# A chunked RWKV block: row tiles of 64 for each head in place of placed copies of r, a compact state, and a new order of the recurrence's step

## The chip, the cores and the metric

One core of a Trainium2 chip runs the whole program. The metric is device time in microseconds (us) of one execution; lower is better. The engines are TensorE (PE, with its weight loads PEld), VectorE (DVE), ScalarE (ACT), GpSimd (POOL) and SyncE (SP), which here only issues transfers (DMA). They work each in its own order and wait for one another on semaphores. TensorE writes to PSUM, which has 8 banks of 512 float32 values in each of 128 partitions.

## What is computed

The block takes 4096 tokens of 1024 channels through a layer norm, a token-mixing attention with 16 heads of 64 channels, a second layer norm and a product with eight summed matrices. The part at issue is the recurrence of each head and what follows it:

```
def step(S, inputs):
    r_t, k_t, v_t, w_t = inputs
    kv = k_t[..., :, None] * v_t[..., None, :]
    out_t = jnp.einsum('bhn,bhnm->bhm', r_t, u[None, :, :, None] * kv + S)
    S = kv + w_t[..., :, None] * S
    return (S, out_t)
...
out = (out - mean) * jax.lax.rsqrt(var + EPS)
out = out.reshape(Bq, Tq, Cq) * ln_gamma + ln_beta
out = out * g
return jnp.einsum('bta,ca->btc', out, W_o)
```

All data are float32; the projections run as three products of split operands.

## The kernel before

Four phases run one after the other: the front (mixing), the streams (r, k, v, g by large products), the recurrence and the last product. Only `recurrence_phase` is changed.

The recurrence handles 32 chunks of 128 tokens. Within a chunk the decayed products of r and k are built in seven levels (0 to 6): a level pairs neighbouring runs of tokens, 1, 2, 4, ... 64 long. Channels lie on the partitions, two heads (64 channels each) in one block of 128, eight blocks (`CB`). For a level TensorE multiplies the left halves of k with the right halves of r (`level`, the bank `ps_a`). Then POOL multiplies the left halves of k by the decay of the run to their right (`scale_k`, L1090), and DVE the right halves of r by the decay to their left (`scale_r`, L1140); the next level reads the results.

Two heads share the 128 rows of a block and must not mix. So ACT copies r into `rbd` before each level, each head's 64 rows to its own columns, with zeros elsewhere (`place_r`, L1276, two copies a level; two buffers). A level then takes 32 products (levels 0 to 4), 16 (level 5) or 8 (level 6) over all 128 rows. On the chip a float32 product is two matmuls and two weight loads; a transpose or a product of the split operands is one of each.

The other work of a step `i` belongs to earlier chunks, and each engine has it in an order written out by hand in its `body`. On TensorE: the diagonal's sums (`bonus_sums`, `turn_sums`), the state's addition (`state_part`), the outputs of chunk i-1 (`outputs`: r times the state, L1492, and the chunk's own products `at` times v, L1497), transposes of the normed output (`turn_norm`) and of k (`turn_k`), and the projection with W_o of chunk i-4 (`project`, 48 matmuls of 512 columns, cut into portions by `PORTIONS`). DVE copies the levels out of PSUM (`copy_level`) and updates the state (`add_state`, L1173, 16 instructions of 64x64, because the state is kept as a 128x128 square of two diagonal blocks). ACT does the squares, the norm's scaling, `spread_near` and the copies into `at` and `kt`.

`steps` writes out steps 0 to 5 and the last steps one by one, and runs the 24 steps between as a hardware loop of 12 turns with two steps each. SP issues the loads of w and k (`load_kw`), of r and v (`load_rv`), of g and x, and the stores, waiting before each until its buffer is free.

```
PORTIONS = {0: (0, range(12)), 2: (0, range(12, 24)), 4: (1, range(8)), 5: (1, range(8, 16)),
            6: (1, range(16, 24))}
```

Of the kernel before, what the change touches and what calls it, by code (L numbers as in the profile page):

```python
# [871 lines left out]
def recurrence_phase(nc, rT, kT, wT, gT, v, faaaa, gamma, beta, ident_dram, mask_dram, x, w_o, x1_dram):  # L872
# [5 lines left out]

    with ExitStack() as ctx:
# [17 lines left out]
        rbd = sb("rbd", [P, 2, CB, 2 * HALF])  # L897
# [7 lines left out]
        state = sb("state", [P, 2, CB, P])  # L905
# [6 lines left out]
        split_load, split_high, split_low, w_low = load_split(nc, ctx, phase, [(w_o, wo_hi, wo_lo)], SLOTS=2)  # L912
        ps_a = [ps(f"a{n}", [P, 512]) for n in range(4)]
        ps_o = [ps(f"o{n}", [P, 512]) for n in range(2)]
# [4 lines left out]
        rv_loaded = [sem(f"rv_loaded{n}") for n in range(2)]  # L919
# [3 lines left out]
        passed = sem("passed")  # L923
# [6 lines left out]
        o_done = sig("o_done", 2)  # L930
# [8 lines left out]
        n_done = sig("n_done", 2)  # L939
        s_added = sig("s_added")  # L940
# [5 lines left out]
        rbd_done = sig("rbd_done", LEVELS)  # L946
# [10 lines left out]
        N_ZEROED = 5  # L957
# [41 lines left out]
        def weight_pieces(i):  # L999

            return range(2 * i, 2 * i + 2) if isinstance(i, int) and 2 * i < CB else ()
# [3 lines left out]
        SUMS, TURNED, UPPER, KEYS = 0, 5, 7, 10  # L1005

        def level_bank(l):

            return ps_a[(1 + l if l < 4 else UPPER + l - 4) % 4]

        def by_pair(ap):

            return ap.rearrange("p (x o j) r -> p x o j r", o=2, j=2)

        @block.sync
        def _(sp):
# [19 lines left out]
            def load_rv(i, parity, of):  # L1036
                q = (parity + of) % 2
                cols = bass.ds((i + of) * CHUNK, CHUNK)
                sp.dma_start(rb[:, q], rT[:, :, cols]).then_inc(rv_loaded[q], 16)
                sp.dma_start(vb[:, q], v[cols, :]).then_inc(rv_loaded[q], 16)  # L1040

            load_kw(0, 0, 0)
            load_rv(0, 0, 0)

            def body(i, pair, parity):
                if has(i, -1):
# [5 lines left out]
                split_load(sp, weight_pieces(i))  # L1052
                if has(i, 5):
                    sp.wait_ge(x1_done.sem, x1_done.now(i - 5))
                    sp.dma_start(x1_dram[bass.ds((i - 5) * CHUNK, CHUNK), :], xb[:, 1 - parity]
                                 ).then_inc(stored.sem, 16)
                if has(i, -1):

                    sp.wait_ge(o_done.sem, o_done.now(i - 1))
                    sp.wait_ge(s_done.sem, s_done.now(i - 1))  # L1060
                    load_rv(i, parity, 1)
                if has(i, 2):

                    sp.wait_ge(y_done.sem, old(y_done, i, 3))
                    sp.dma_start(gb[:], gT[:, :, bass.ds((i - 2) * CHUNK, CHUNK)]).then_inc(g_loaded, 16)
                if has(i, 3):
                    sp.wait_ge(stored.sem, old(stored, i, 5))
                    sp.dma_start(xb[:, 1 - parity], x[bass.ds((i - 3) * CHUNK, CHUNK), :]
                                 ).then_inc(x_loaded[1 - parity], 16)

# [28 lines left out]
        def _(dve):  # L1099
            for s in (p_done, cp_done, diag_done, r_done, rk_done, gn, n_done, s_added, y_done, ylo_done, x1_done):  # L1100
                s.grant(dve)
            for tile in (rbd, state, bonus, near):
                dve.memset(tile[:], 0.0).then_inc(zeroed, 1)
# [3 lines left out]
            def block_decays(i, pair, parity, of):  # L1107
# [4 lines left out]
                dve.wait_ge(s_added.sem, old(s_added, i, 2 - of))  # L1112
                dve.wait_ge(r_done.sem, old(r_done, i, 2 - of))
                for l in range(LEVELS):
# [6 lines left out]
            def products(i, pair, parity, of):  # L1121
# [3 lines left out]
                dve.wait_ge(rv_loaded[q], 32 * (use_of(pair, parity, of) + 1))  # L1125

# [3 lines left out]
            def scale_r(i, parity, l):  # L1130

                dve.wait_ge(rbd_done.sem, rbd_done.now(i, l))
# [9 lines left out]
            def copy_level(i, l):  # L1142
# [10 lines left out]
                src = level_bank(l)[:, :H * QUAD // 2].rearrange("p (h n s) -> p h n s", h=H, s=1 << l)  # L1153
# [10 lines left out]

            def add_state(i, parity):

                dve.wait_ge(s_done.sem, s_done.now(i - 1))
                dve.wait_ge(s_added.sem, old(s_added, i, 2))
                dve.wait_ge(o_done.sem, old(o_done, i, 2))
# [7 lines left out]
                added.then_inc(s_added.sem, 1)  # L1177
# [10 lines left out]
            def normed(i):  # L1188
# [7 lines left out]
                for n in range(2):  # L1196
                    dst = heads(nrm[:, 512 * n:512 * n + 512])
                    dve.tensor_tensor(dst, heads(ps_o[n][:]), by(grs[:, H // 2 * n:H // 2 * n + H // 2], dst.shape),
                                      ALU.mult).then_inc(n_done.sem, 1)

            def gate(i):

                dve.wait_ge(yt_done.sem, yt_done.now(i - 3))
                dve.wait_ge(g_loaded, 16 * (i - 2))
# [15 lines left out]
            block_decays(0, 0, 0, 0)  # L1220
            products(0, 0, 0, 0)
            scale_r(0, 0, 0)

            def body(i, pair, parity):
                for l in range(LEVELS):
                    if l == 0 and has(i, 2):
                        normed(i)
                    if has(i) and l + 1 < LEVELS:
                        scale_r(i, parity, l + 1)
                    if l == 3 and has(i, 4):  # L1230
                        add_input(i, pair, parity, 0)
                    if has(i) and l < LOW:
                        copy_level(i, l)
                    if l == 2 and has(i):
                        copy_diagonal(i)
                    if l == 2 and has(i, 1):
                        add_state(i, parity)
                    if l == 3 and has(i, 3):
                        gate(i)
                    if l == 4 and has(i, 3):  # L1240
                        y_low(i, parity)
                    if l == 5 and has(i) and has(i, -1):
                        block_decays(i, pair, parity, 1)
                    if l == 6 and has(i, 1):
                        head_variances(i)
                    if l == 6 and has(i) and has(i, -1):
                        products(i, pair, parity, 1)
                    if l == 6 and has(i, 4):
                        add_input(i, pair, parity, 1)
                    if l == 6 and has(i) and has(i, -1):  # L1250
                        scale_r(i + 1, 1 - parity, 0)
# [5 lines left out]
        def _(act):  # L1257
            for s in (d_copied, rbd_done, near_done, wide_done, sq_done, rooted, yt_done, yhi_done, kt_copied):
# [3 lines left out]

            def place_r(i, parity, l):

                if l:
                    act.wait_ge(r_done.sem, r_done.now(i, l - 1))

                if l >= 2:
                    act.wait_ge(a_done.sem, a_done.now(i, l - 2))
                else:  # L1270
                    act.wait_ge(a_done.sem, a_done.now(i - 1, LEVELS - 2 + l))
# [5 lines left out]
                placed.then_inc(rbd_done.sem, 1)  # L1277

            def place_first(i, pair, parity, of):
                q = (parity + of) % 2  # L1280
                act.wait_ge(rv_loaded[q], 32 * (use_of(pair, parity, of) + 1))
                place_r(i + of, q, 0)

            def copy_sums(i):
# [3 lines left out]
                act.copy(turned[:], ps_a[SUMS][:, :CHUNK]).then_inc(d_copied.sem, 1)  # L1288

            def copy_turned(i):  # L1290
# [3 lines left out]
                src = ps_a[SUMS][:, CHUNK:CHUNK + P].rearrange("p (j r) -> p j r", j=GB)  # L1294
                for half in range(2):
                    copied = act.copy(dsb[:, H // 2 * half:H // 2 * half + H // 2].rearrange("p (j m) -> p j m", m=2),
                                      src[:, :, 2 * half:2 * half + 2])
# [12 lines left out]
            def copy_fifth(i, parity):  # L1310
                act.wait_ge(a_done.sem, a_done.now(i, 5))
                act.wait_ge(o_done.sem, old(o_done, i, 2))
                for k in range(2):
# [564 lines left out]
```

## Time and profile before

| | us |
|---|---|
| median of three runs | 3747.94 |
| lowest and highest | 3741.09, 3750.32 |
| profiled execution | 3743.32 |
| its span, first to last instruction | 3741.5 |

The recurrence takes the stretch from about 1992 to 3318 us of the span: steps 0 to 5 until 2197 us, the loop until 3182 us, then the last two chunks and the drain. In the views, "x" counts instructions, a bracket at a row's end is the idle time of the engine just before and the instruction that ended it, and "issue" means that the engine waited for nothing that the profile shows. Matmuls overlap, so a stretch of them is read from the start of its first row to the start of the row behind it.

### The profile page before, as it was taken

The numbers are of one execution on the slowest core, as the hardware profiler recorded it, in microseconds if no ns is written. First come the engines' busy times: TensorE is split into PE (matmuls) and PEld (weight loads), VectorE is DVE, ScalarE is ACT, GpSimd is POOL, SyncE is SP. The second block draws the span as 40 slices with busy tenths as digits, with TensorE's granted clock in tenths as the row PEclk, the third lists the DMA queues.
The fourth block names the chain that finished last, engine by engine and source line by source line (L and its number), as shares of the span: only waits on it lengthen the run. The fifth ranks groups of instructions, "written<-read, shape, count | busy, mean of one in ns | idle before, by whom it ended". The sixth has DMA issues, their size and how long they took to land. (4 is left out here: it accounts for less than half of the span.)

```text
span 3741.5 us, 75323 instructions
## 1 busy us (share of the span) xinstructions
PE 3202.9 (86%) x29024; PEld 2389.9 (64%) x29024; DVE 1940.9 (52%) x2994; ACT 1295.5 (35%) x2293; POOL 971.2 (26%) x685
## 2 busy tenths in 40 slices
PE   6999599999999999789994677767777777859999
PEld 2222288888888888668883455555555555648887
DVE  6764355565556445455425665555555555533332
ACT  3553322222223222122214554554455445522221
POOL 1110143433434334234312222212222222101221
PEclk9998599999999999899996799888989988989999
DMA  6543443353335333333314332332233232232221
GB/s 197 165 140 103 140 155 119 124 170 121 126 121 171 123 119 122 113 119 122 122 57 118 97 98 83 102 97 81 81 103 93 85 95 89 74 120 84 90 90 68
DMA packets 332864, 420.74 MB, mean 112 GB/s; under 512 B 32792, under 2 KB 198040, under 8 KB 332600
## 3 DMA queue, kind: packets, MB, share of 16 engines
q1 hardware_dynamic: 332600, 416.80, 34.7%
q8 instruction: 217, 3.56, 0.4%
q14 instruction: 47, 0.39, 0.0%
HBM read 270.43 MB, written 144.71 MB: 111 GB/s over the span
## 5 line engine op out<-in xcount | busy, mean ns | idle before, releaser
L694 POOL TENSOR_TENSOR p_xx<-p_h 128x512 f32<-128x512 f32 x256 | 392.3, 1533 | 1043.6 <-DVE p_prod L746 875.7
L855 PE MATMUL p_out<-p_hi,p_whi 128*128 128x512 f32 x1536 | 604.1, 393 | 5.3 <-DVE p_wlo L733 5.3
L855 PE MATMUL p_out<-p_lo,p_whi 128*128 128x512 f32 x1536 | 605.3, 394 | 0.0
L855 PE MATMUL p_out<-p_hi,p_wlo 128*128 128x512 f32 x1536 | 604.2, 393 | 0.0
L746 DVE SCALAR_TENSOR_TENSOR p_prod<-p_mix,p_maa,p_xx 128x512 f32<-128x512 f32 x256 | 192.0, 750 | 629.3 <-issue 463.9
L807 ACT ACTIVATE p_stage<-p_out 128x512 f32<-128x512 f32 x256 | 153.1, 598 | 775.4 <-PE p_out L855 775.4
L1090 POOL TENSOR_TENSOR r_kb<-r_kb,r_decays 128x512 f32<-128x512 f32 x192 | 222.4, 1158 | 725.2 <-PE r_a L1455 420.6
L1140 DVE TENSOR_TENSOR r_rb<-r_rb,r_decays 128x512 f32<-128x512 f32 x192 | 143.4, 747 | 469.2 <-ACT r_rbd L1276 468.1
L738 DVE TENSOR_TENSOR p_lo<-p_xf,p_hi 128x512 fp32r<-128x512 f32 x256 | 365.0, 1434 | 0.2
L855 PEld LDWEIGHTS p_out<-p_hi,p_whi 128*128 128x128 f32 x1536 | 291.9, 190 | 69.4 <-issue 5.8
L855 PEld LDWEIGHTS p_out<-p_hi,p_wlo 128*128 128x128 f32 x1536 | 291.4, 190 | 64.8
L855 PEld LDWEIGHTS p_out<-p_lo,p_whi 128*128 128x128 f32 x1536 | 291.6, 190 | 62.6
L1276 ACT COPY r_rbd<-r_rb 64x512 f32<-64x512 f32 x448 | 281.7, 629 | 66.0 <-DVE r_rb L1140 38.3
L799 ACT CAST p_hi<-p_xf 128x512 fp32r<-128x512 f32 x256 | 159.1, 622 | 324.5 <-DVE p_xf L751 324.5
L1546 PE MATMUL r_w<-r_wohi,r_yhi 128*128 128x512 f32 x512 | 233.5, 456 | 34.9 <-DVE r_xb L1218 31.0
L1546 PE MATMUL r_w<-r_wolo,r_yhi 128*128 128x512 f32 x512 | 226.7, 443 | 0.0
L1546 PE MATMUL r_w<-r_wohi,r_ylo 128*128 128x512 f32 x512 | 226.2, 442 | 0.0
L855 PE MATMUL p_out<-p_whi,p_hi 128*128 128x512 f32 x512 | 201.5, 394 | 13.9 <-DVE p_lo L738 13.8
L1812 PE MATMUL o_f<-o_wfhi,o_hhi 128*128 128x512 f32 x512 | 205.1, 401 | 0.0
L1814 PE MATMUL o_f<-o_wfhi,o_hlo 128*128 128x512 f32 x512 | 202.5, 395 | 0.0
L1813 PE MATMUL o_f<-o_wflo,o_hhi 128*128 128x512 f32 x512 | 202.4, 395 | 0.0
L855 PE MATMUL p_out<-p_whi,p_lo 128*128 128x512 f32 x512 | 201.2, 393 | 0.0
(137 smaller groups left out, 5271.5 us busy)
## 6 DMA issues: line engine op xcount, KB each, us to landing
p_h<-hT SPq DMA_DIRECT2D x256, 256.5 KB, 2.9
p_factor<-in_factors SPq DMA_DIRECT2D x128, 256.0 KB, 2.8
n_x<-in_hidden SPq DMA_DIRECT2D x32, 512.0 KB, 6.0
hT<-n_h SPq DMA_DIRECT2D x64, 256.0 KB, 2.9
wT<-n_stage SPq DMA_DIRECT2D x64, 256.0 KB, 2.1
kT<-p_stage SPq DMA_DIRECT2D x64, 256.0 KB, 2.1
rT<-p_stage SPq DMA_DIRECT2D x64, 256.0 KB, 2.1
gT<-p_stage SPq DMA_DIRECT2D x64, 256.0 KB, 2.1
```

Of the source, the lines that this page charges most:

```text
L694: pool.tensor_tensor(xx[:, b % 2, :], h[:, b, 0:WIN], h[:, b, 1:WIN + 1], ALU.subtract).then_inc(xx_ready.sem, 1)
L738: dve.tensor_tensor(lo[:, parity, b, :], xf[:, b % 2, :], hi[:, parity, b, :].bitcast(F32), ALU.subtract).then_inc(lo_ready.sem, 1)
L746: dve.scalar_tensor_tensor(prod[:, b % 2, :], ps_mix[b % 2][:], maas[:, s, b:b + 1], xx[:, b % 2, :], ALU.add, ALU.mult).then_inc(prod_rea ...
L799: act.copy(hi[:, parity, b, :], xf[:, b % 2, :]).then_inc(hi_ready.sem, 1)
L807: act.activation(stage[:, b % 4, :], ps_out[b % 4][:], function).then_inc(copied.sem, 1)
L855: mm = pe.matmul(ps_out[n % 4][:], left, right, start=b == 0 and xs is hi and ws is w_hi, stop=b == CB - 1 and xs is lo)
L1090: pool.tensor_tensor(left, left, by(right_decay, left.shape), ALU.mult).then_inc(k_done.sem, 1)
L1276: placed = act.copy(dst.rearrange("p b (n s) -> p b n s", s=1 << l), right)
L1546: mm = pe.matmul(ps_w[:], left[:, parity, b, :], right[:, b, cols], start=n == 0, stop=n == 3 * CB - 1)
L1812: pe.matmul(ps_f[g][:], h_hi[:, parity, b, :], wf_hi[:, b, cols], start=b == 0, stop=False)
L1813: pe.matmul(ps_f[g][:], h_hi[:, parity, b, :], wf_lo[:, b, cols], start=False, stop=False)
L1814: mm = pe.matmul(ps_f[g][:], h_lo[:, parity, b, :], wf_hi[:, b, cols], start=False, stop=b == CB - 1)
```

## The change

Each head becomes a tile of 64 rows. A level multiplies `kb[rows]` with `rb[rows]` for the rows of one head, straight from r, and each of the two heads of a block writes to its own PSUM bank (`ps_a` is now two pairs of banks, `ps_o` one pair). `rbd` and `place_r` are gone; `scale_r(l)` now waits for level l itself, and level l+1 for both `scale_k(l)` and `scale_r(l)`. The products double in number: 64 for levels 0 to 4, 32 for level 5, 16 for level 6, with half the rows and half the columns each.

The state is kept as 64 columns for each head. r times the state becomes 16 products of 64 rows and 64 columns in place of 8 of 128 and 128, grouped ahead of the `at` products. On DVE the state's update becomes two instructions, `decay_state` and `add_state`.

The order is rewritten on all engines. The k transposes of chunk i move to level 0 of step i+1, `state_part` moves behind level 4, the first half of the projection runs a step earlier (chunk i-3 behind levels 5 and 6) and the second half in the following step's levels 0 to 4. Only four steps of drain are left. r and v are loaded on semaphores of their own. W_o is split in three steps in place of four.

```diff
-        rbd = sb("rbd", [P, 2, CB, 2 * HALF])
-        state = sb("state", [P, 2, CB, P])
+        state = sb("state", [P, 2, CB, HEAD])
-        ps_a = [ps(f"a{n}", [P, 512]) for n in range(4)]
-        ps_o = [ps(f"o{n}", [P, 512]) for n in range(2)]
+        ps_a = [ps(f"a{n}", [P, 2, 512]) for n in range(2)]
+        ps_o = ps("o", [P, 2, 512])
-            for i in range(NCH - 2, NCH + 5):
+            for i in range(NCH - 2, NCH + 4):
...
-                dve.wait_ge(rbd_done.sem, rbd_done.now(i, l))
+                dve.wait_ge(a_done.sem, a_done.now(i, l))
...
-                for b in range(CB):
-                    for j in range(2):
-                        rows = slice(HEAD * j, HEAD * j + HEAD)
-                        added = dve.scalar_tensor_tensor(
-                            state[rows, parity, b, rows], state[rows, 1 - parity, b, rows],
-                            decay_view(1 - parity, LEVELS)[rows, b, :], ps_s[rows, HEAD * b:HEAD * b + HEAD],
-                            ALU.mult, ALU.add)
+                kept = state[:, parity]
+                dve.tensor_tensor(kept, state[:, 1 - parity], by(decay_view(1 - parity, LEVELS)[:, :, 0], kept.shape),
+                                  ALU.mult).then_inc(s_decayed.sem, 1)
...
+                dve.tensor_tensor(kept, kept, ps_s[:].rearrange("p (b m) -> p b m", m=HEAD), ALU.add
+                                  ).then_inc(s_added.sem, 1)
...
-                for j in range(2):
-                    rows = slice(HEAD * j, HEAD * j + HEAD)
-                    right = halves(rb[rows, parity], l)[:, :, :, 1, :]
-                    dst = rbd[rows, (l + parity) % 2, :, HALF * j:HALF * j + HALF]
-                    placed = act.copy(dst.rearrange("p b (n s) -> p b n s", s=1 << l), right)
...
                     pe.wait_ge(k_done.sem, k_done.now(i, l - 1))
-                wait_level_bank(i, l)
-                pe.wait_ge(rbd_done.sem, rbd_done.now(i, l))
+                    pe.wait_ge(r_done.sem, r_done.now(i, l - 1))
+                wait_pair(i, l)
...
-                        for q in range(P // QUAD):
-                            rows = slice(QUAD * q, QUAD * q + QUAD)
-                            mm = pe.matmul(bank[rows, QUAD * b:QUAD * b + QUAD], kb[:, parity, b, rows],
-                                           placed[:, b, :, QUAD // 2 * q:QUAD // 2 * q + QUAD // 2],
-                                           start=True, stop=True)
+                        n = (QUAD // 2) >> l
+                        for j in range(2):
+                            rows = slice(HEAD * j, HEAD * j + HEAD)
+                            for q in range(P // QUAD):
+                                mm = pe.matmul(bank[QUAD * q:QUAD * q + QUAD, j, HEAD * b:HEAD * b + QUAD // 2],
+                                               kb[rows, parity, b, QUAD * q:QUAD * q + QUAD],
+                                               right[rows, b, n * q:n * q + n], start=True, stop=True)
...
-            PORTIONS = {0: (0, range(12)), 2: (0, range(12, 24)), 4: (1, range(8)), 5: (1, range(8, 16)),
-                        6: (1, range(16, 24))}
+            SECOND = {0: range(6), 1: range(6, 8), 2: range(8, 10), 3: range(10, 18), 4: range(18, 24)}
+            FIRST = {5: range(12), 6: range(12, 24)}
```

How the rows stand on TensorE from level 1 on, in step 30, which is written out behind the loop and has the order of the loop's steps. `r_a<-r_rbd,r_kb` is a level, `r_s<-r_vb,r_kt` the state's addition, `r_o` the outputs; an "x" counts products. Before:

```order
L1455 MATMUL r_a<-r_rbd,r_kb 32x32 x32
L1424 MATMUL r_a<-r_ident,r_turned 128x128
L1476 MATMUL r_s<-r_vb,r_kt 64x64 x16
L1492 MATMUL r_o<-r_state,r_rb 128x128
L1497 MATMUL r_o<-r_vb,r_at 32x64 x8
```

After, the same place on TensorE, with the level on r itself:

```order
L1433 MATMUL r_a<-r_rb,r_kb 32x16 x64
L1401 MATMUL r_s<-r_ident,r_turned 128x128
L1478 MATMUL r_o<-r_state,r_rb 128x64 x8
L1483 MATMUL r_o<-r_vb,r_at 32x64 x32
L1527 MATMUL r_w<-r_wohi,r_yhi 128x512
L1527 MATMUL r_w<-r_wolo,r_yhi 128x512
```

The level has twice the products with half the columns, half of the outputs stand together behind it, the state's addition has left this place and two matmuls of the projection have come to it.

On ACT, from the start of step 30 on; `r_rbd<-r_rb` is a placing of r, `r_turned` and `r_dsb` belong to the diagonal, `r_sq` are the squares. Before:

```order
L1343 COPY r_kt<-r_a 128x512 x2
L1288 COPY r_turned<-r_a 128x128
L1276 COPY r_rbd<-r_rb 64x8x64 x2
L1296 COPY r_dsb<-r_a 128x8 x2
L1276 COPY r_rbd<-r_rb 64x8x64 x2
L1349 ACTIVATE r_sq<-r_o 128x512
L1276 COPY r_rbd<-r_rb 64x8x64 x4
L1361 CAST r_yhi<-r_yt 128x1024
```

After, from the start of step 30 on ACT:

```order
L1279 COPY r_turned<-r_s 128x128
L1334 COPY r_kt<-r_a 128x512 x2
L1353 CAST r_yhi<-r_yt 128x1024
L1288 COPY r_dsb<-r_s 128x2x4 x2
L1341 ACTIVATE r_sq<-r_o 128x512 x2
L1325 ACTIVATE r_yt<-r_a,r_bet,r_gam 128x128 x8
```

No copy of r stands on ACT any more; the copies of k come behind the diagonal's, and the cast of y has moved ahead of the squares.

## Rows read from the trace of the kernel before

**Rows 1.** The page's head.
```profile
span 3741.5 us, 75323 instructions
```

**Rows 2.** Windows, two loop turns: stretch; length; busy time (count) by engine; clock; DMA.
```profile
2686.90:2768.60 81.70, 62.65 (x1250) 47.47 (x1250) 46.01 (x92) 40.61 (x82) 18.27 (x14) 0.87 0.30 92
2768.60:2851.90 83.30, 62.46 (x1250) 47.58 (x1250) 46.78 (x92) 40.70 (x84) 17.44 (x14) 0.88 0.29 89
```

**Rows 3.** Waits in one turn, 2686.9 to 2768.6: total us, times, longest.
```profile
DVE r_rb L1140 <- ACT r_rbd L1276: 33.0, 10, 5.6
...
PE r_a L1461 <- ACT r_rbd L1276: 4.3, 2, 2.2
...
PE r_a L1417 <- issue: 4.3, 1, 4.3
...
PE r_a L1417 <- ACT r_at L1325: 3.0, 1, 3.0
```

**Rows 4.** Timeline of TensorE in a loop step: start, duration, engine, line, names, count.
```profile
2736.33 0.76 PE L1455 MATMUL r_a<-r_rbd,r_kb 128*32 128x32 f32 x64
2737.02 0.33 PE L1424 MATMUL r_a<-r_ident,r_turned 128*128 128x128 f32 x1
2737.28 1.15 PE L1476 MATMUL r_s<-r_vb,r_kt 128*64 128x64 f32 x32
2738.36 0.49 PE L1492 MATMUL r_o<-r_state,r_rb 128*128 128x128 f32 x2
2738.78 0.43 PE L1497 MATMUL r_o<-r_vb,r_at 128*32 128x64 f32 x16
2739.14 0.49 PE L1492 MATMUL r_o<-r_state,r_rb 128*128 128x128 f32 x2
...
2743.62 0.50 PE L1546 MATMUL r_w<-r_wohi,r_yhi 128*128 128x512 f32 x1
...
2746.56 0.76 PE L1455 MATMUL r_a<-r_rbd,r_kb 128*32 128x32 f32 x64
...
2748.82 1.09 PE L1516 MATMUL r_a<-r_ident,r_nrm 128*128 128x128 f32 x8
2749.84 0.76 PE L1455 MATMUL r_a<-r_rbd,r_kb 128*32 128x32 f32 x64
...
2755.86 1.08 PE L1461 MATMUL r_a<-r_rbd,r_kb 128*32 128x64 f32 x32 [2.15 <-ACT r_rbd L1276]
```

**Rows 5.** Timelines of TensorE and SP's queue: inside a turn, then at a turn's end.
```profile
2654.19 0.39 PE L1455 MATMUL r_a<-r_rbd,r_kb 128*32 128x32 f32 x21 [2.50 <-issue]
...
2766.66 0.94 SPq L1034 DMA_DIRECT2D r_kb<-kT  x1
...
2768.82 0.63 PE L1417 MATMUL r_a<-r_rk,r_bonus 128*32 128x128 f32 x12 [2.95 <-ACT r_at L1325]
...
2774.29 0.64 PE L1417 MATMUL r_a<-r_rk,r_bonus 128*32 128x128 f32 x4 [4.83 <-issue]
2774.61 1.17 PE L1455 MATMUL r_a<-r_rbd,r_kb 128*32 128x32 f32 x64
```

**Rows 6.** Instruction DMA: packets, MB, share; one turn (2686.88 to 2768.62), then 2742.6 to 2746.1.
```profile
q8 instruction: 12, 0.20, 1.0%
...
q8 instruction: 2, 0.03, 4.1%
```

**Rows 7.** Timelines of ACT, DVE and POOL in loop steps.
```profile
2742.31 1.25 ACT L1276 COPY r_rbd<-r_rb 64x512 f32<-64x512 f32 x2
...
2738.93 0.69 DVE L1140 TENSOR_TENSOR r_rb<-r_rb,r_decays 128x512 f32<-128x512 f32 x1 [3.97 <-ACT r_rbd L1276]
...
2745.42 4.68 DVE L1173 SCALAR_TENSOR_TENSOR r_state<-r_state,r_decays,r_s 64x64 f32<-64x64 f32 x16
...
2776.66 1.35 DVE L1140 TENSOR_TENSOR r_rb<-r_rb,r_decays 128x512 f32<-128x512 f32 x1 [6.08 <-ACT r_rbd L1276]
...
2775.95 1.50 POOL L1090 TENSOR_TENSOR r_kb<-r_kb,r_wb 128x512 f32<-128x512 f32 x1 [13.00 <-PE r_a L1455]
```

More of the change, by code:

```diff
@@ L1218, in add_input @@
                 dve.tensor_tensor(own, ps_w[:], own, ALU.add).then_inc(x1_done.sem, 1)
-            block_decays(0, 0, 0, 0)
+            block_decays(0, 0, 0, 0, range(LEVELS))
             products(0, 0, 0, 0)
-            scale_r(0, 0, 0)
             def body(i, pair, parity):
+                ahead = has(i) and has(i, -1)
                 for l in range(LEVELS):
+                    if l == 0 and has(i, 4):
+                        add_input(i, pair, parity, 0)
+                    if l == 5 and has(i, 4):
+                        add_input(i, pair, parity, 1)
+                    if has(i):
+                        scale_r(i, parity, l)
+                    if has(i) and l < LOW:
+                        copy_level(i, parity, l)
@@ L1246, in body @@
-                    if l == 6 and has(i) and has(i, -1):
+                    if l == 3 and ahead:
+                        block_decays(i, pair, parity, 1, range(2))
+                    if l == 4 and has(i, 1):
+                        head_variances(i)
+                    if l == 5 and has(i, 2):
+                        gate(i)
+                    if l == 5 and has(i, 1):
+                        add_state(i, parity)
+                    if l == 6 and ahead:
                         products(i, pair, parity, 1)
-                    if l == 6 and has(i, 4):
-                        add_input(i, pair, parity, 1)
@@ L1250, in body @@
-                    if l == 6 and has(i) and has(i, -1):
-                        scale_r(i + 1, 1 - parity, 0)
+                    if l == 6 and ahead:
+                        block_decays(i, pair, parity, 1, range(2, LEVELS))
                 split_low(dve, weight_pieces(i))
@@ L1257, in _ @@
         def _(act):
[L1258 removed]
+            for s in (d_copied, near_done, wide_done, sq_done, rooted, yt_done, yhi_done, kt_copied):
                 s.grant(act)
@@ L1476, in state_part, with outputs @@
                         mm = pe.matmul(ps_s[HEAD * j:HEAD * j + HEAD, HEAD * b:HEAD * b + HEAD], kt[:, cols],
-                                       vb[:, parity, cols], start=True, stop=True)
+                                       vb[:, 1 - parity, cols], start=True, stop=True)
                 mm.then_inc(s_done.sem, 1)
-            def outputs(i, parity, quarter):
-                n, second = divmod(quarter, 2)
-                if not second:
-                    pe.wait_ge(n_done.sem, old(n_done, i, 2, n))
+            def outputs(i, pair, parity, half):
+                own = 1 - parity
+                if half == 0:
+                    pe.wait_ge(v_loaded[own], 16 * (use_of(pair, parity, -1) + 1))
+                    pe.wait_ge(n_done.sem, old(n_done, i, 2))
                     pe.wait_ge(r_done.sem, r_done.now(i - 1))
@@ L1489, in outputs @@
                     pe.wait_ge(wide_done.sem, wide_done.now(i - 1))
-                for b in range(2 * quarter, 2 * quarter + 2):
-                    at_col = (b % GB) * P
-                    pe.matmul(ps_o[n][:, at_col:at_col + P], rb[:, parity, b, :], state[:, parity, b, :],
-                              start=True, stop=False)
+                for b in range(GB * half, GB * half + GB):
                     for j in range(2):
-                        head = 2 * b + j
-                        for c in range(0, P, QUAD):
-                            mm = pe.matmul(ps_o[n][c:c + QUAD, at_col + HEAD * j:at_col + HEAD * j + HEAD],
-                                           at[:, parity, head, c:c + QUAD],
-                                           vb[:, parity, head * HEAD:(head + 1) * HEAD], start=False, stop=j == 1)
@@ L1500, in outputs @@
-                if second:
+                        rows = slice(HEAD * j, HEAD * j + HEAD)
+                        pe.matmul(ps_o[:, j, HEAD * b:HEAD * b + HEAD], rb[rows, own, b, :], state[rows, own, b, :],
+                                  start=b == 0, stop=False)
+                for b in range(GB * half, GB * half + GB):
+                    for j in range(2):
+                        for c in range(0, P, QUAD):
+                            mm = pe.matmul(ps_o[c:c + QUAD, j, HEAD * b:HEAD * b + HEAD],
+                                           at[:, own, CB * j + b, c:c + QUAD],
+                                           vb[:, own, P * b + HEAD * j:P * b + HEAD * j + HEAD],
+                                           start=False, stop=b == CB - 1)
@@ L1534, in project @@
-            def project(i, parity, g, some):
+                    pe.wait_ge(cp_done.sem, cp_done.now(i, 2))
+                else:
+                    pe.wait_ge(wide_done.sem, wide_done.now(NCH - 1))
+                    pe.wait_ge(kt_copied.sem, kt_copied.now(NCH - 1))
+                    pe.wait_ge(yt_done.sem, yt_done.now(i - 3))
+                for b in range(CB):
+                    mm = pe.transpose(pair_of(parity, TURNED)[:, b // GB, (b % GB) * P:(b % GB + 1) * P],
+                                      nrm[:, b * P:(b + 1) * P], ident[:])
+                    if b % GB == GB - 1:
+                        mm.then_inc(nt_done.sem, 1)
@@ new lines, in turn_keys, with project @@
+            def turn_keys(i, parity):
+                pe.wait_ge(wide_done.sem, wide_done.now(i - 1))
+                pe.wait_ge(k_done.sem, k_done.now(i - 1))
+                for b in range(CB):
+                    mm = pe.transpose(pair_of(parity, KEYS)[:, b // GB, (b % GB) * P:(b % GB + 1) * P],
+                                      kb[:, 1 - parity, b, :], ident[:])
+                    if b % GB == GB - 1:
+                        mm.then_inc(kt_done.sem, 1)
+            def project(chunk, own, g, some):
```

306 lines of the change are left out of this document (132 added, 174 removed).

## The prediction

> **What bounds the kernel now.** I read the windows of two loop turns first: a turn is two steps, 81.7 and 83.3 us [rows 2], so a step takes 41.25 us on average, and 24 of the 32 steps lie in the loop. TensorE is the busiest engine there, 62.65 of 81.7 us; DVE has 46.0, ACT 40.6 and POOL 18.3, so no other engine can be the bound as a whole. TensorE's own 19 us of idle time a turn are what to explain, and the waits of one turn name them [rows 3]: level 5 for ACT's placing of r (4.3), the first work of a turn for ACT's copies (3.0) and for "issue" (4.3). DVE waits still more, 33.0 us a turn, for the same placing; it has no need to hurry, so that costs little. The timeline then shows how a step is filled [rows 4]: between level 1 and level 3 no gap stands, and TensorE does the level, the state's addition, the outputs and the projection back to back; gaps stand where it has too little to do between two levels, as before level 5 (2.15 us).
>
> The "issue" waits need a view of their own [rows 5]. At a turn's end TensorE does 12 of the 16 matmuls of the diagonal's sums, stands still for 4.83 us with nothing to wait for, and does the other 4. The same happens inside a turn, in the middle of a level (2.50 us, behind 43 of its 64 matmuls). The instruction queue explains both: in that turn it brings 12 packets, 0.20 MB, so about 16.7 KB each [rows 6], while TensorE runs 1250 matmuls and 1250 weight loads [rows 2]. Two of the 12 belong to the turn's end, where the jump breaks a packet off, so I take 250 matmuls and loads to a packet. Where TensorE uses them fast, two packets start within a window of 3.5 us [rows 6]. So a packet is not free: it can cost 3.5 us, and 5.5 from the start of the 12 to the start of the 4 at the turn's end, where 1 MB of w and k had been asked for 2 us earlier [rows 5]. The Trainium skill (Runtime: NRT & Kernel Launch, Instruction fetch mechanics) says that an engine takes its instructions in blocks of 16 KiB, 256 each, and fetches the next while it works on the present one, "mostly hidden". The size agrees with the 16.7 KB here; the 2.50 us inside a level show that it is not always hidden.
>
> **The change, part by part.**
>
> *Placing of r.* Seven times two copies on ACT go, 1.25 us for two [rows 7], 8.8 us a step. Their place in the chain is taken by DVE's scaling of r, 0.69 us [rows 7], which now starts with POOL's scaling of k when a level is done. POOL needs up to 1.50 [rows 7], so the r side is hidden beside it. Run together they slow each other: beside that POOL instruction a DVE one took 1.35 us in place of 0.69 [rows 7]. From a level's end the next can start some 2 to 3 us later either way, and TensorE now has 2.2 us or more of other work behind every level. Queued behind DVE's new wait for a level are its own copies of the level, the norm and the state, all of which have a slot or more to spare. So the waits for the placing go, and no wait of the same kind comes.
>
> *State.* 16 instructions, 4.68 us [rows 7], become two of 128x512, about 0.69 each as the scaling of r. DVE is not the bound; nothing on the path.
>
> *Levels 0 to 4.* 64 matmuls take 0.69 us now (start of the level to the next row) [rows 4], 10.8 ns each. They become 128, with half the columns and eight tiles in place of four. If only the columns and tiles counted, a level would stay at 0.69 or fall; if each matmul keeps its 10.8 ns, it takes 1.38; if it costs what a matmul of the outputs does (16 in 0.36 us, 22.5 ns [rows 4]), 2.9. The trace has no two tiles of rows at work at once. I take 1.38, the row of the same operation, and keep 0.69 and 2.9 for the bounds. The skill's page TensorEngine Tiling (Array Packing), Instruction Overhead, warns against this change: every matmul costs about 60 cycles, so the tiling factor should not come from a dimension that is small already, and here 32 columns become 16. By an estimate from that page, 60 cycles at 2.4 GHz are 25 ns, and 128 of them, one behind the other, 3.2 us; the 10.8 ns of the rows already lie under it for matmuls in different tiles.
>
> *Outputs.* r times the state has eight parts of 0.42 us each now [rows 4], 3.4 us a step; with half the columns and two tiles of rows I take half, 1.7, between a quarter and no gain. The `at` part is unchanged, 8 of 0.36 [rows 4], 2.9 us.
>
> *TensorE's own time in the new step.* Levels 0 to 4 and what stands behind them: five levels 6.9; diagonal 0.6 and its transpose 0.26; transposes of k and of the norm, 1.02 each; state 1.08; outputs 1.7 and 2.9; 24 projection matmuls at 0.245 (12 in 2.94 us) 5.9 [rows 4, 5]. Sum 21.4 us. Levels 5 and 6 with 24 projection matmuls behind them: about 1.0, 0.9 and 5.9, so 7.8 (level 5 is 1.08 now [rows 4]). Together 29.2 us a step, against 41.25.
>
> *Instructions.* The doubled products are 768 more matmuls and loads a step: 5 x 64 for levels 0 to 4, 32 for level 5, 16 for level 6, 16 for the state's product, each with a load. So 1250 + 768 = 2018. Of these 1778 lie in levels 0 to 4 and the work behind them, 7.1 packets; 240 in levels 5 and 6, one packet. **Here the bound moves.** 7.1 packets at 3.5 us are 24.9 us, more than the 21.4 us that TensorE needs for them; the one of levels 5 and 6 has 7.8 us, so it hides the fetch behind it. That gives 24.9 + 7.8 = 32.7 us. Two things come on top. Loads of data delay a packet: 5.5 in place of 3.5 us behind w and k [rows 5]. These loads are now asked for behind level 0, where packets are short of time, so I add 2.0 us a step. And a turn's end costs 5.8 us now from its first matmul to the first level's, of which 0.6 is work [rows 5], so 2.6 us a step; since the last 12 projection matmuls stand queued ahead of the jump and cover part of it, I take 1.5 (between nil and 2.6). The step is then 36.2 us.
>
> *DMAs.* The same transfers, in another order. k's buffer is free one level later than now and wanted two levels earlier by DVE, for `block_decays` at level 3; three slots of 4 us and more lie between, and the present loads never stop TensorE [rows 3]. Nothing, as long as a slot is over 3 us.
>
> *Outside the loop.* Eight steps and the drain. The first steps have no projection and are paced by levels; the drain loses half a chunk of projection, 5.9 us, and the last two steps gain some 2 us each. I take 10 us off, between 25 off and 10 on.
>
> **Sum.** 24 x (41.25 - 36.2) = 121, and 10: 131 us. The profiled execution took 3743.3 us (span 3741.5 [rows 1]), so 3612; it lies 4.6 us under the median of the runs, within their spread.
>
> **Rivals.**
>
> *Packets stay hidden.* If they come early enough throughout, TensorE's own 29.2 us decide, with 2.6 for the turn's end: 31.8 us a step, 227 us and the 10 off, 3506. For it: between level 1 and level 3 a block of some 340 matmuls and loads runs in 5 us without a gap now [rows 4]. Against it: the new step uses packets twice as fast for five levels on end, and a gap of 2.50 us stands there already at half the rate [rows 5]. The skill's "mostly hidden" is this case.
>
> *Matmuls of 16 columns cost as those of 64.* At 2.9 us a level the first five slots need 29.0 us, over the packets' 24.9: 29.0 + 7.8 + 1.5 = 38.3, 71 and 10 off, 3662. By the page's 25 ns the level would be 3.2 us, the step 39.8 and the time 3698.
>
> *Packets cost more than they are seen to: slower.* At 4.5 us a packet, 7.1 x 4.5 + 7.8 + 1.5 = 41.25, and the gain is gone. At 5.0, halfway to the 5.5 of the turn's end, the step is 44.8, 85 us more, and with the 10 off 3818. For it: data loads run for a good part of a step, and each fetch that meets them is late. Against it: the 3.5 us are seen in a step that has the same loads.
>
> *The change does not do what it says:* if DVE came late to the scaling of r, the chain level, DVE, level would take the place of the placing. Seven times 1.38 + 1.35 + 1.50, even one behind the other, are 29.6 us, under 36.2; it decides nothing.
>
> **Chances.** The forecast, packets that pace five slots at 3.3 to 4.0 us each (34.8 to 39.8 us a step): 0.55, 3580 to 3700. Packets hidden: 0.18. Dear small matmuls: 0.08, of which a part lies within the forecast's range. Slower by packets: 0.19, part of it still near nil. A range of 3510 to 3765 leaves out a little of the hidden case and the worse half of the slower one. A measurement of this kernel can tell about 0.3%, 11 us, from no change. Faster by more than that: 0.55 + 0.18 + 0.04 = 0.77; within it 0.06; slower 0.17.
>
> **What would show it.** Right: no wait for placing; TensorE's gaps in levels 0 to 4 of kind "issue", in the middle of levels and outputs, 16 to 18 instruction packets a turn with spacings of 3.5 us or more; a turn of 70 to 78 us; a level about 1.4 us. Wrong: level gaps that end on POOL or DVE (then the chain is the bound), a turn near 64 us without "issue" gaps (packets hidden), or levels of 2.9 us and no gaps (dear matmuls).

## The result, and the profile after

The changed kernel takes 3706.91 us (median of four runs, 3703.95 to 3710.23) beside 3746.35 of the kernel before in the same comparison: ratio 0.9896, 95% interval 0.9879 to 0.9913, so 39 us or 1.0% faster. The prediction said 131 us, 3612. The profiled execution took 3710.23 us.

The page's head, and the windows of two loop turns, of levels 0 to 4 of a step with the work behind them, and of levels 5 and 6 (columns as in [rows 2]):

```profile
span 3708.4 us, 98838 instructions
...
2672.00:2752.70 80.70, 64.00 (x2030) 51.82 (x2022) 44.20 (x64) 23.62 (x54) 23.13 (x14) 0.85 0.32 96
2752.70:2832.50 79.80, 65.42 (x2030) 52.48 (x2022) 42.98 (x64) 23.67 (x54) 23.66 (x14) 0.83 0.32 96
2717.49:2748.54 31.05, 22.80 (x890) 18.95 (x890) 16.56 (x27) 8.72 (x20) 8.19 (x5) 0.89 0.25 71
2710.28:2717.49 7.21, 7.21 (x125) 5.55 (x121) 6.11 (x6) 3.39 (x9) 3.12 (x2) 1.00 0.72 220
```

A turn fell from 82.5 us to 79.9 on average (11 turns, from one branch to the next on TensorE), not to the 72.4 of the prediction. ACT lost 17 us of work a turn, as the diff says. TensorE has 2030 matmuls for 1250. Levels 5 and 6 run without a pause, 7.21 us; levels 0 to 4 take 31.05, of which TensorE works 22.80. The waits of that turn (total, times, longest), and its instruction queue:

```profile
PE r_a L1433 <- issue: 10.1, 5, 3.0
...
PE r_w L1527 <- issue: 3.8, 1, 3.8
...
PE r_o L1478 <- issue: 1.7, 1, 1.7
...
PE r_s L1461 <- issue: 1.0, 2, 0.7
...
q8 instruction: 18, 0.29, 1.5%
```

No matmul waits for placing any more, nor for ACT or DVE at all: against [rows 3], all 16.6 us are "issue", and 18 packets come in place of the 12 of [rows 6]. Where these waits stand is seen in TensorE's timeline, at the turn's end, in the first step and in the second:

```profile
2678.14 1.20 PE L1433 MATMUL r_a<-r_rb,r_kb 64*32 64x16 f32 x123 [3.02 <-issue]
2680.64 0.30 PE L1433 MATMUL r_a<-r_rb,r_kb 64*32 64x16 f32 x5 [1.30 <-issue]
...
2692.96 1.38 PE L1433 MATMUL r_a<-r_rb,r_kb 64*32 64x16 f32 x127 [2.12 <-issue]
...
2696.44 1.97 PE L1478 MATMUL r_o<-r_state,r_rb 64*128 64x64 f32 x15 [1.70 <-issue]
...
2721.87 1.26 PE L1433 MATMUL r_a<-r_rb,r_kb 64*32 64x16 f32 x128
2723.06 0.33 PE L1401 MATMUL r_s<-r_ident,r_turned 128*128 128x128 f32 x1
2723.35 1.11 PE L1478 MATMUL r_o<-r_state,r_rb 64*128 64x64 f32 x16
2724.39 1.10 PE L1483 MATMUL r_o<-r_vb,r_at 128*32 128x64 f32 x64
2725.41 0.50 PE L1527 MATMUL r_w<-r_wohi,r_yhi 128*128 128x512 f32 x1
2729.69 0.39 PE L1527 MATMUL r_w<-r_wolo,r_yhi 128*128 128x512 f32 x1 [3.77 <-issue]
2730.02 1.32 PE L1433 MATMUL r_a<-r_rb,r_kb 64*32 64x16 f32 x126
2733.76 0.28 PE L1433 MATMUL r_a<-r_rb,r_kb 64*32 64x16 f32 x2 [2.42 <-issue]
2733.98 1.97 PE L1478 MATMUL r_o<-r_state,r_rb 64*128 64x64 f32 x16
2735.88 1.89 PE L1483 MATMUL r_o<-r_vb,r_at 128*32 128x64 f32 x64
```

All of these but the first, behind the jump, cut a level, the outputs or a portion in the middle, as a late packet would. The longest, 3.77 us, points to SP's queue: w, k and x of the next step are asked for at 2720.87 to 2722.16. From 2721.00 to 2727.10 the data move 1.52 MB and no instruction packet starts; the next one starts within 0.3 us after, 7.8 us behind the packet before it (the queues, first to 2727.10, then to 2727.40):

```profile
2720.87 0.38 SPq L1038 DMA_DIRECT2D r_wb<-wT  x1
2721.34 0.53 SPq L1038 DMA_DIRECT2D r_kb<-kT  x1
2722.16 0.34 SPq L1065 DMA_DIRECT2D r_xb<-in_hidden  x1
...
q1 hardware_dynamic: 2198, 1.52, 84.6%
...
q1 hardware_dynamic: 2219, 1.57, 82.5%
q8 instruction: 1, 0.02, 1.0%
```

The measure for the experiments: over the 22 middle steps, levels 0 to 4 with what stands behind them take 31.2 us on average (from the first matmul of level 0 to the first of level 5), and the rest with the turn's end 8.7. The prediction had 24.9 + 2.0 = 26.9 and 7.8 + 1.5 = 9.3. So the whole miss lies in levels 0 to 4.

### The profile page after: what moved, and what is told of

It is laid out like the page before. It is cut to its first block and busy times, and to the rows that moved or that the text cites. A ratio compares the mean times of both kernels' runs of the same rounds, so it can differ in the third digit from the quotient of the medians.

```text
span 3708.4 us, 98838 instructions
## 1 busy us (share of the span) xinstructions
PE 3262.0 (88%) x41312; PEld 2479.4 (67%) x41312; DVE 1869.6 (50%) x2545; ACT 1022.5 (28%) x1845; POOL 1072.9 (29%) x685
## 5 line engine op out<-in xcount | busy, mean ns | idle before, releaser
L1097 POOL TENSOR_TENSOR r_kb<-r_kb,r_decays 128x512 f32<-128x512 f32 x192 | 312.7, 1629 | 723.4 <-PE r_a L1433 586.8
L1433 PE MATMUL r_a<-r_rb,r_kb 64*32 64x16 f32 x20480 | 229.9, 197 | 197.5 <-issue 158.2
L1433 PEld LDWEIGHTS r_a<-r_rb,r_kb 64*32 64x32 f32 x20480 | 205.0, 116 | 296.5 <-issue 295.8
L1146 DVE TENSOR_TENSOR r_rb<-r_rb,r_decays 128x512 f32<-128x512 f32 x192 | 133.7, 696 | 490.1 <-PE r_a L1433 444.1
L855 PEld LDWEIGHTS p_out<-p_hi,p_wlo 128*128 128x128 f32 x1536 | 291.5, 190 | 64.6
L1527 PE MATMUL r_w<-r_wolo,r_yhi 128*128 128x512 f32 x512 | 207.5, 405 | 25.1 <-issue 25.1
L1527 PE MATMUL r_w<-r_wohi,r_ylo 128*128 128x512 f32 x512 | 214.5, 419 | 0.0
```

Of the source, the lines that this page charges most:

```text
L855: mm = pe.matmul(ps_out[n % 4][:], left, right, start=b == 0 and xs is hi and ws is w_hi, stop=b == CB - 1 and xs is lo)
L1097: pool.tensor_tensor(left, left, by(right_decay, left.shape), ALU.mult).then_inc(k_done.sem, 1)
L1433: mm = pe.matmul(bank[QUAD * q:QUAD * q + QUAD, j, HEAD * b:HEAD * b + QUAD // 2], kb[rows, parity, b, QUAD * q:QUAD * q + QUAD], right[ro ...
L1527: mm = pe.matmul(ps_w[:], left[:, own, b, :], right[:, b, cols], start=n == 0, stop=n == 3 * CB - 1)
```

## The experiments

Theory: instruction packets pace levels 0 to 4, and the loads hold them back more than I allowed. Rivals: TensorE's own work, partly at the lower clock, sets the pace; or the jump at a turn's end; or placing was the better bargain.

**Loads cut to an eighth.**

```diff
-                    sp.dma_start(tile[:, q], src[:, :, cols]).then_inc(kw_loaded[q], 16)
+                    sp.dma_start(tile[:, q, :n], src[:, :n, cols]).then_inc(kw_loaded[q], 16)
```

with `n` 1 in place of 8 blocks in the loop, and the same for r, v, g and x. A second kernel cuts w, k and x alone.

> The changed kernel, with the loads of w, k, r, v, g and x cut to an eighth of their bytes inside the loop (the rest of each buffer keeps what it held, so this leaves out seven eighths of the input there); instructions, waits and the stores stay. In the changed kernel a turn is 79.9 us on average, of which TensorE stands still 16.7 us, and packets come 6.3 to 7.8 us apart where a burst of 0.5 to 1.5 MB of loads runs. Theory late packets (each burst holds back one instruction packet): these spacings fall to 3.5 to 4 us, a step from 39.9 to about 34.6 (7.1 packets of 3.5, 7.2 for levels 5 and 6, 2.5 for the turn's end), time about 3580. If the loads delay packets only by the 2.0 us a step that the prediction took: 37.9 a step, about 3660. Rival clock (TensorE's own work, 9.4 us a turn longer because part of it runs at the lower clock, sets the time and the packets only fill it): no change, 3700 to 3710.

> The changed kernel with only the burst behind level 0 (w, k and x, 1.5 MB in 5.7 to 7.1 us) cut to an eighth inside the loop; r, v and g are loaded whole. What it leaves out is seven eighths of w, k and x there. With all loads cut the time fell by 105 us, to 3602. Theory late packets: this burst meets the steps' scarcest packet (6.3 and 7.8 us to the next one, stalls of 2.1 and 3.8 us) and makes most of it, some 70 us, time about 3635. Rival (bytes count, wherever they run: half the bytes, half the effect): about 3655. Rival (the bursts of r, or of v and g, are the dear ones): 3680 or more.

3602.09 us (3592.20 to 3607.85), ratio to the kernel before 0.9623 (0.9599 to 0.9648); and 3636.83 (3631.38 to 3645.93), 0.9705 (0.9684 to 0.9725). With all loads small a turn takes 70.8 us on average and levels 0 to 4 27.0; with w, k and x alone 28.6. So the seven eighths that are left out cost 4.2 us a step, those of the burst behind level 0 2.6 of it. Two turns with small loads:

```profile
2615.40:2687.00 71.60, 62.97 (x2027) 50.87 (x2018) 44.17 (x64) 23.49 (x54) 23.12 (x14) 0.88 0.10 30
2687.00:2755.80 68.80, 59.97 (x2026) 48.49 (x2018) 44.19 (x64) 23.48 (x54) 23.12 (x14) 0.93 0.10 31
...
PE r_a L1438 <- issue: 5.8, 4, 2.2
...
PE r_o L1483 <- issue: 2.5, 2, 2.3
```

Same instructions, 8.5 us of "issue" in the first of these turns, for 16.6. The theory of late packets stands in its size too; 3580 was a little too low. That TensorE's own work alone sets the time (3700 to 3710) falls.

**Loop written out**, of the changed kernel and of the one before, and of the changed one with small loads.

```diff
-            with eng.Fori(3, NCH // 2 - 1) as pair:
-                for parity in range(2):
-                    body(2 * pair + parity, pair, parity)
-            for i in range(NCH - 2, NCH + 4):
+            for i in range(6, NCH + 4):
```

> The changed kernel with the 24 steps of the loop written out, so that there is no jump; nothing else differs. In the changed kernel the two waits behind a jump are 3.2 and 1.8 us on average (the first level's start, and again 126 of its matmuls later). Theory jump (they come only from the block that the jump throws away): 12 times 5.0 us go, 60 us, time about 3647. Rival paced (the packets come at their own pace whether there is a jump or not, and the waits move to another place): 3690 to 3707. Second rival, fresh code (a block that was never run before comes later than one that was): slower than 3707.

> The kernel before with its loop written out, for a comparison with the changed kernel written out (3664, 43 us less than with its loop). The kernel before stands still 4.7 us at a turn's end with nothing to wait for. Theory jump: 12 times 4.7 us go, 56 us, or by the share that came back in the changed kernel (43 of 60) 40 us: time 3690 to 3705. Rival (there the wait for ACT's copies at the same place is the one that counts, and the packet comes beside it): 3730 to 3745.

> The changed kernel written out, and all its loads of the 24 middle steps cut to an eighth: neither a burst nor a jump holds a packet back. Theory, the prediction's pace of 3.5 us a packet: 7.1 x 3.5 + 7.2 = 32.1 us a step, 187 us below 3707, time 3520. If the two effects simply add (105 and 43): 3559. Rival own work (without loads TensorE's work, partly at the lower clock, already sets the pace): 3580 to 3602.

3663.76 us (3662.75 to 3665.77), ratio 0.979 (0.9773 to 0.9806): 43 us off, 1.8 us a step, where the theory of the jump had 60. The kernel before: 3656.31 (3652.64 to 3658.14), 0.9758 (0.9738 to 0.9778): 90 us off, 3.7 us a step, far over both figures expected. **Without a loop the change gains nothing**: what it gained with the loop is a cheaper turn's end. The 90 us are 7.5 us a turn, nearly the sum of the two waits at the turn's end in [rows 3], 4.3 us of "issue" and 3.0 for ACT's copies; written out, neither is left there. So the wait that is put down to ACT came with the jump too; by what way was not tried.

With small loads and no loop: 3598.34 (3590.67 to 3609.05), within the spread of 3602; the pace of 3.5 us a packet (3520) is refuted. There levels 5 and 6 lose the turn's end (8.3 to 7.3 us) and levels 0 to 4 take most of it back (27.0 to 27.8). The time lies where the rival of TensorE's own work had it (3580 to 3602), but its work does not set it alone: in the turn below TensorE works 60.18 of 71.30 us, and stands still on "issue" for the other 11.

```profile
2504.70:2576.00 71.30, 60.18 (x2026) 48.37 (x2026) 45.16 (x65) 23.48 (x54) 22.59 (x14) 0.95 0.09 30
```

**More instructions, at two places.** 64 products ahead of level 1, or of level 6:

```diff
+                if l == 1:
+                    more = halves(rb[:, parity], 4)[:, :, :, 1, :]
...
+                                pe.matmul(bank[QUAD * q:QUAD * q + QUAD, j, HEAD * b:HEAD * b + QUAD // 2],
+                                          kb[rows, parity, b, QUAD * q:QUAD * q + QUAD],
+                                          more[rows, b, q:q + 1], start=True, stop=True)
```

> The changed kernel with 64 more products (128 matmuls, 128 weight loads, 16 columns each, the form of level 4) ahead of level 1 of every step; level 1 then writes over their results. Their own time is about 1.26 us at the full clock, as a level's. Theory late packets: one more packet in a stretch that packets pace, 3.5 to 4.4 us a step, 32 steps, 112 to 141 us, time 3819 to 3848. Rival clock or own work: 1.26 us a step at the full clock and 2.5 at the lower one, 3747 to 3787, and the same as with these products in level 6.

> The same 64 products ahead of level 6 in place of level 1, where a step has 24 projection matmuls of 512 columns and few instructions around. Theory late packets: the extra packet is fetched beside the projection, so only the own time of about 1.26 us a step counts, 40 us, time 3747 or a little more; 70 to 100 us less than with them in level 1. Rival clock or own work: as in level 1, no difference by place.

3813.90 us (3812.55 to 3824.44), ratio 1.020 (1.0178 to 1.0221), and 3793.64 (3790.89 to 3798.49), 1.014 (1.0123 to 1.0158). In the loop a step grew by 3.2 us with them in level 1 and by 1.9 in level 6. The place counts, as the theory has it, but less than it said: 20 us between the two, not 70 to 100. Both costs lie between a packet's 3.5 to 4.4 and the products' own 1.26. Half of the 87 us of level 6 come from outside the loop (the loop's first turn ends 34 us later); the first steps have no projection to hide a packet, which may be the reason.

**The old levels in the new order.** ACT places r again, and a level takes all 128 rows:

```diff
-                                mm = pe.matmul(bank[QUAD * q:QUAD * q + QUAD, j, HEAD * b:HEAD * b + QUAD // 2],
-                                               kb[rows, parity, b, QUAD * q:QUAD * q + QUAD],
-                                               right[rows, b, n * q:n * q + n], start=True, stop=True)
+                            mm = pe.matmul(dst[rows, b], kb[:, parity, b, rows],
+                                           placed[:, b, :, QUAD // 2 * q:QUAD // 2 * q + QUAD // 2],
+                                           start=True, stop=True)
```

> The changed kernel's order, state, outputs and loads, but the levels of the kernel before: ACT places r, and a level multiplies all 128 rows of a block at once, half the products. This takes 736 matmuls and loads out of a step's 2018, so 5.0 packets in place of 7.9, 4.4 of them in levels 0 to 4. Theory late packets: 4.4 x 3.5 and about 4.5 of delay by the loads, 7.2 for levels 5 and 6 and 2.5 for the turn's end, about 30 us a step in place of 39.9, time 3470; up to 3565 if every level waits some 0.5 us for the placing. Rival placing (the copies of r on ACT held the levels before, and will again): a step of 40 us or more, time 3700 or above.

3508.02 us (3499.72 to 3512.07), ratio 0.9374 (0.9354 to 0.9394). A turn takes 67.5 us. Two turns, the instruction packets of the first, and waits over 11 turns:

```profile
2563.20:2631.70 68.50, 56.79 (x1288) 44.84 (x1286) 40.82 (x65) 41.17 (x85) 17.68 (x14) 0.90 0.37 112
2631.70:2701.40 69.70, 59.29 (x1286) 46.92 (x1282) 40.51 (x64) 41.25 (x84) 17.68 (x14) 0.85 0.37 110
...
q8 instruction: 12, 0.20, 1.2%
...
PE r_a L1463 <- issue: 90.0, 46, 3.0
...
PE r_a L1463 <- ACT r_rbd L1288: 2.7, 1, 2.7
```

The placing, with all its copies back on ACT (41 us a turn), holds TensorE once in 11 turns (six more waits, 8.2 us in all, are for ACT's copies into `at`). So the order, the compact state and the rest of the bundle are worth some 235 us beside the kernel before, and the row tiles of the levels, put on top of them, take 199 back (3508 to 3707). The rival of placing falls.

What the row tiles cost is not waiting alone. Eleven turns of the changed kernel, and of this one:

```profile
2273.20:3151.70 878.50, 710.73 (x22208) 572.62 (x22198) 474.83 (x704) 259.82 (x594) 259.34 (x154) 0.85 0.32 96
...
2226.10:2968.40 742.30, 625.22 (x14108) 494.79 (x14106) 445.23 (x706) 449.70 (x903) 196.39 (x154) 0.90 0.38 112
```

A turn is 79.9 us in the one and 67.5 in the other. Of these 12.4 us, TensorE's standing still makes 4.6 (15.3 to 10.6) and its work 7.8 (64.6 to 56.8). Of the work, 19.3 and 12.0 us a turn were done at the lower of the two clocks, which is half the other; half of the difference, 3.7 us, is what the clock adds. The other 4.1 are the work itself: a level without a stall takes 1.19 us for 0.69.

**The projection dealt evenly**, 4, 6, 7, 6, 5, 10, 10 over the levels, with and without a loop, and on placed levels:

```diff
-            SECOND = {0: range(6), 1: range(6, 8), 2: range(8, 10), 3: range(10, 18), 4: range(18, 24)}
-            FIRST = {5: range(12), 6: range(12, 24)}
+            SECOND = {1: range(6), 2: range(6, 13), 3: range(13, 19), 4: range(19, 24)}
+            FIRST = {5: range(10), 6: range(10, 20)}
```

> The changed kernel with the 48 projection matmuls of a step dealt 4, 6, 7, 6, 5, 10, 10 over levels 0 to 6 in place of 6, 2, 2, 8, 6, 12, 12, so that more of them stand where packets are late; DVE's addition of the input moves behind level 0 with them. Theory late packets: four matmuls more, 0.9 us, fill the waiting of levels 0 to 4 and levels 5 and 6 get as much shorter, and the burst behind level 0 meets more work: 0.9 to 1.5 us a step, 22 to 36 us, time 3670 to 3685. Rival (the order of the projection matters nothing, since loads and the jump make the waits): 3700 to 3710.

> The changed kernel with the projection dealt 4, 6, 7, 6, 5, 10, 10 and no loop. With the loop this dealing was 22 us slower than the changed kernel, and the first wait behind the jump was 5.1 us where it had been 3.2. Theory: the jump alone made it slower, so without one the dealing gains, 0.3 us a step or a little more by the loop's turns without their ends: 3645 to 3657, below the 3664 of the changed kernel without a loop. Rival (the dealing itself is worse, since DVE's addition of the input now comes behind level 0): 3670 to 3690.

> Placed levels in the changed order, with the projection dealt as in the kernel with 4, 6, 7, 6, 5, 10, 10. Theory late packets: between nothing and 20 us below the kernel with placed levels, since with 5 packets a step fewer are late; 3450 to 3550. Rival (levels wait for the placing): a gain of up to 1 us a level, since slots 1 and 2 have more work behind the level; 40 us or more below the kernel with placed levels.

> The same with the loop written out. Theory jump: as with the changed kernel (43 us less there), some 40 to 60 us less than with the loop, 3400 to 3500. Rival paced: under 15 us less.

> The kernel with placed levels, dealt projection and no loop (3441, about 30.0 us a step), with the projection dealt 4, 4, 4, 8, 8, 10, 10, DVE's norm ahead of its addition of the input, and ACT's scaling of the norm ahead of the placing for level 5. Its waits a step were 1.5 us at level 5 for ACT's scaling of the norm and 1.4 us at the outputs for DVE's norm. Theory: both go, 2.9 us a step, time 3371 or, if half of it turns up elsewhere, 3405. Rival (the packets or the placing take their place): 3430 to 3445.

On the changed kernel 3729.02 us (3725.05 to 3743.91), ratio 0.9971 (0.9959 to 0.9983), 22 us slower than without the dealing; the expectation missed. The stall behind the jump grew, to 4.3 to 6.2 us in the turns where it was 2.9 to 3.5:

```profile
2684.95 1.42 PE L1433 MATMUL r_a<-r_rb,r_kb 64*32 64x16 f32 x127 [4.86 <-issue]
```

Without the loop it takes 3662.57 (3656.50 to 3669.84), as the changed kernel without one, between the two expectations: the loss needs the jump, and the dealing alone is worth nothing. Why the packet behind the jump comes later with two matmuls less ahead of it was not tried. On placed levels: 3498.61 (3494.40 to 3502.00) with the loop, some 9 us less than undealt; 3441.12 (3437.77 to 3444.16) without it, 57 us less. The last kernel, dealt 4, 4, 4, 8, 8, 10, 10 and with two waits for ACT and DVE moved away, takes 3413.06 (3402.16 to 3429.63), ratio 0.9118 (0.908 to 0.9155), a little over the 3371 to 3405 expected: it beats both kernels, by 333 and 294 us.

## Why the prediction was wrong

*The placing.* Right that no wait for it is left, wrong in what that is worth: with placing in the new order hardly one is left either, at half the products.

*Levels.* 1.38 us was taken, 1.19 measured (2721.87 to 2723.06), 9.3 ns a matmul. r times the state: 1.04 us a half at the full clock, 2.1 a step, for 1.7; the `at` part 2.0 for 2.9 (1.02 a half, 2724.39 to 2725.41). The rival of dear matmuls falls. The Trainium skill's warning (TensorEngine Tiling (Array Packing), Instruction Overhead) not to tile a small dimension fits the outcome. The estimate of 25 ns a matmul, one behind the other, from its 60 cycles does not: in eight tiles they start 9.3 ns apart here.

*Packets.* Their number (16 to 18 a turn), their place and the kind of wait were right. **The failed step is "7.1 packets at 3.5 us are 24.9 us", with "2.0" for the loads.** Measured: 27.0 us with the loads cut to an eighth, and 4.2 for the rest of the loads; the two errors, 2.1 and 2.2 us a step, are the whole miss in levels 0 to 4, and 103 us in 24 steps. (Levels 5 and 6 with the turn's end gave 14 us of it back, 8.7 for 9.3 a step, and some 9 of the 10 us outside the loop did not come: 98 us, as from 3612 to the profiled 3710.)

For the first error, 3.5 us came from the one pair of packets in [rows 6], 3.3 us apart, and not from a mean. With small loads the packets of the loop's turns come 4.0 us apart (median), and 3.5 to 5.9 in the turn from 2615 us, apart from the jump: 3.5 where TensorE stood still for one, 5.9 where it worked longer on the block before. I had set the sum of the fetches against the sum of the work (24.9 over 21.4), where each block costs the larger of its own two; that this makes the 2.1 us is read from the spacings and was not isolated. For the second, I took the 2.0 from one packet behind w and k; in the changed kernel the burst has x in it as well, 1.5 MB in 5.7 us, and the packet came at its end. With 2.6 us a step this burst costs more than the 2.0, and the loads outside it another 1.6 us (28.6 less 27.0), for which the prediction had no term.

The sum had no term for the clock either: TensorE worked 19.3 us of a turn at the lower level, for 13.6 before (means over 11 turns). How much of the 4.4 us a packet this makes was not isolated.

*The turn's end.* 2.6 us a step were taken for before and 1.5 for after; writing the loop out gives 3.7 and 1.8 back. The difference, taken as 1.1, was 1.9.

*Outside the loop.* 10 us were taken; the spans differ by 33.1 us, of which 12 turns make 12 x 2.64 = 31.7, so 1.4 is left.

*Rivals.* Packets hidden: no. The Trainium skill's "mostly hidden" (Runtime: NRT & Kernel Launch, Instruction fetch mechanics) does not hold here, where 16.6 us of an 80.7 us turn are "issue". The rival "packets cost more" came nearest: levels 0 to 4 take 31.2 / 7.1 = 4.4 us a packet, just short of the 4.5 at which I had the gain end. Its argument against, that the present step has the same loads, failed: the loads were the same, but they now met packets that were needed at once.

## What to carry to other kernels

Count an engine's instructions beside its work: a tiling that doubles small matmuls can cost in the work, in the fetch and in the clock at once, as here. Set fetch against work block by block, not as two sums, and look at which data bursts run when a block is asked for. And when a change is a bundle, price its parts apart: here the order with the compact state was worth some 235 us, and the row tiles of the levels took 199 back.

## What the runs showed of the hardware

No instruction packet of some 16 KB started while nearly all of a burst of 1.5 MB of data was moved, 5.7 us; when the packet behind it was asked for, the trace does not show.

Between the two stalls that end at 2729.69 and 2733.76 stand 127 matmuls with their loads, about a packet's worth. A packet started 1.38 us after TensorE went on (2731.07) and took 1.24 us, and TensorE went on again 1.45 us behind it: 4.1 us for a block that it works through in 1.65. Between 2692.96 and 2696.44 it is the same, with 1.11, 0.88 and 1.49 us. This looks as if only one block were fetched ahead.

Writing out twelve turns of a loop gave 90 us in one kernel and 43 in the other.

A stall seems to cost twice. In a stretch that stands behind a stall of 2.12 us (to 2692.96) and holds one of 1.70, both of "issue", the granted clock was 0.50, so 1.2 GHz:

```profile
2694.00:2700.00 6.00, 4.30 (x114) 3.96 (x104) 2.13 (x3) 0.00 (x0) 1.65 (x1) 0.50 0.02 5
```

There 16 matmuls of r times the state took 1.90 us (2733.98 to 2735.88, in a like stretch) in place of 1.04. The three stretches at this level in the turn from 2672 us begin 0.2 to 1.5 us behind stalls of 2.1 to 3.8 us; that the stalls bring them on is read from this order and was not tried. In the last kernel a stretch of two steps, with TensorE at work for 51.60 of 55.70 us, has a granted clock of 1.00:

```profile
2576.70:2632.40 55.70, 51.60 (x1300) 40.62 (x1287) 41.38 (x65) 40.78 (x83) 19.32 (x14) 1.00 0.45 135
```

POOL's scaling of k rose from 1164 to 1632 ns (means over 11 turns), now that DVE's scaling of r waits for the same level and runs beside it; with placed levels, where DVE waits for the placing, it took 1207. DVE's took 693 ns, for 748 before, so the 1.35 us in place of 0.69 of [rows 7] did not become the rule. TensorE waits for neither.
